# A GNN layer on one core: edges sorted by an on-chip bitonic sort, with the edge sums and the node stage rebuilt

**Profile.** One profiled execution on the slowest core, in us unless ns is written; L12 is line 12 of the kernel. 1 busy time (PEld: TensorE's weight loads), 2 busy tenths in 40 slices (PEclk: granted clock), 3 DMA queues, 4 the chain that ended last, 5 costly groups with the idle time before them and its releaser, 6 DMA issues. The chain is left out here.

```text
span 4065.9 us, 74562 instructions
## 1 busy us (share of the span) xinstructions
PE 3277.7 (81%) x19479; PEld 2542.8 (63%) x19479; DVE 3359.2 (83%) x9808; ACT 1783.3 (44%) x4229; POOL 2837.1 (70%) x2286
## 2 busy tenths in 40 slices
PE   4366666666666399999999999999999999958777
PEld 4366655665566277777777777777777777733333
DVE  9877777777777499999999999999999999965554
ACT  4355555555555344444444444444444444432222
POOL 4377777777777778888888887888888888621110
PEclk9999999999999699999999999999999999978888
DMA  0022222222222244444444444444444444311111
GB/s 34 8 76 72 72 75 75 72 72 75 75 73 72 73 120 119 124 121 122 123 119 124 119 125 118 124 119 125 118 125 120 123 121 122 100 42 52 56 54 51
DMA packets 305267, 377.11 MB, mean 93 GB/s; under 512 B 181342, under 2 KB 190485, under 8 KB 305113
## 3 DMA queue, kind: packets, MB, share of 16 engines
q0 software_dynamic: 243264, 260.27, 24.4%
q1 hardware_dynamic: 48124, 89.99, 7.2%
q10 hardware_dynamic: 13850, 26.51, 2.5%
HBM read 295.68 MB, written 79.20 MB: 92 GB/s over the span
## 5 line engine op out<-in xcount | busy, mean ns | idle before, releaser
L938 PEld LDWEIGHTS ps_sum<-hot,msg 125*128 125x128 f32 x9600 | 1202.6, 192 | 535.6 <-DVE msg L1028 268.7
L834 POOL DMA_INDIRECT got<-table,dst x800 | 1170.2, 1463 | 369.9 <-POOL dst L831 186.0
L938 PE MATMUL ps_sum<-hot,msg 125*128 125x48 f32 (+1 forms) x9600 | 1177.1, 273 | 109.8 <-DVE msg L1028 109.8
L534 POOL DMA_INDIRECT sorted<-rows,place x800 | 954.0, 1192 | 275.5 <-issue 270.0
L924 PE MATMUL ps_w<-wf,hT 128*125 128x512 f32 x1600 | 854.5, 616 | 21.5 <-ACT hT L868 21.5
L877 ACT ACTIVATE vu<-got,erows 125x128 f32<-125x128 f32 x2400 | 723.0, 390 | 41.8 <-DMA got<-table,dst 41.8
L609 PE MATMUL p_h<-wf,fT 21*125 21x128 f32 x1600 | 409.4, 432 | 383.7 <-ACT rows L557 370.0
L609 PEld LDWEIGHTS p_h<-wf,fT 21*125 21x125 f32 x1600 | 352.9, 321 | 421.5 <-issue 232.5
L1015 DVE TENSOR_TENSOR wb<-ps_w,bias 125x512 f32<-125x512 f32 x800 | 546.3, 683 | 25.7 <-PE ps_w L924 16.8
L1026 DVE TENSOR_TENSOR msg<-wb,got 125x256 f32<-125x256 f32 x800 | 498.7, 623 | 3.8
L868 ACT COPY hT<-ps_h 128x500 f32<-128x500 f32 x200 | 115.1, 575 | 767.9 <-PE ps_h L915 767.9
(11 more groups left out here) (210 smaller groups left out, 4600.8 us busy)
## 6 DMA issues: line engine op xcount, KB each, us to landing
erows<-sorted SPq DMA_DIRECT2D x200, 261.7 KB
sorted<-rows,place POOLq DMA_INDIRECT x800, 3.4
got<-table,dst POOLq DMA_INDIRECT x800, 5.8
x_t<-in_x ACTq DMA_DIRECT2D x50, 250.0 KB
table<-table_rows ACTq DMA_DIRECT2D x50, 250.0 KB
x<-in_x SPq DMA_DIRECT2D x25, 500.0 KB
out<-x SPq DMA_DIRECT2D x25, 500.0 KB
fT<-in_edge_attr SPq DMA_DIRECT2D x200, 39.1 KB
```

The source lines that it names most:

```text
L534: pool.indirect_dma_start(a["sorted"], bass.IndirectOffsetOnAxis(ap=place[gr.slot][:, t:t + 1], axis=0), rows[gr.slot][:, t, :], None).the ...
L834: pool.indirect_dma_start(got[gr.slot][:, t, :, :].rearrange("p b c -> p (b c)"), None, a["table"], bass.IndirectOffsetOnAxis(ap=dst4[gr.s ...
L938: last = nc.tensor.matmul(acc[:, cols, :].rearrange("p b w -> p (b w)"), m[:, b, :], o[:, t, hots, :].rearrange("p b w -> p (b w)"), start ...
```

**Timings so far.**

- median of three runs: 4067.68 us (4062.52 to 4068.84)
- profiled execution, span: 4065.9 us, 74562 instructions
- busy over the span: PE 81%, DVE 83%, POOL 70%, ACT 44%
- DMA: 377.11 MB, mean 93 GB/s
- last scatter issued on POOL: at 1393 us

**Reference program.**

```python
# idx_i = src, idx_j = dst, f_ij = edge_attr_20, rcut_ij = edge_weight, r_ij = edge_attr_3
x = layernorm(x)                                                # in the first call below
xs = x[:, :C] @ (W_in2f_s / np.sqrt(C))
xv = jnp.einsum('nci,cf->nfi', x[:, C:].reshape(n, C, 3), W_in2f_v) / np.sqrt(C)
sj = xs[idx_j]
vj = xv[idx_j]
u = r_ij / jnp.linalg.norm(r_ij, axis=-1, keepdims=True)
Yv = Y1_SCALE * u
o0a = sj * Y0
o0b = jnp.einsum('efi,ei->ef', vj, Yv) / np.sqrt(3.0)           # the dot product
s2 = jnp.stack([o0a, o0b], axis=-1).reshape(e, 2 * F)
ova = sj[:, :, None] * Yv[:, None, :]
ovb = vj * Y0
v2 = jnp.stack([ova, ovb], axis=2)
h = shifted_softplus(f_ij @ Wf1 + bf1)
W = (h @ Wf2 + bf2) * rcut_ij[:, None]
m_s = s2 * W[:, :2 * F]
m_v = (v2.reshape(e, 2 * F, 3) * W[:, 2 * F:4 * F, None]).reshape(e, 6 * F)
agg = jax.ops.segment_sum(x_ij, idx_i, num_segments=n)          # x_ij: m_s, m_v (and parts that no output reads)
S = agg[:, :2 * F] @ (W1_s / np.sqrt(2 * F))
V = jnp.einsum('nmi,mc->nci', agg[:, 2 * F:8 * F].reshape(n, 2 * F, 3), W1_v) / np.sqrt(2 * F)
S = shifted_softplus(S) @ (W2_s / np.sqrt(C))
V = jnp.einsum('nci,cd->ndi', V, W2_v) / np.sqrt(C)
# the whole:
x = x + gnn(layernorm(x), ...)       # the above, S and V side by side
x = x + ffn(layernorm(x))            # features of 16 columns, three layers 160 wide, one-hot results
```

**Change tried.** The edges are no longer counted, placed and scattered. `src` and the edge's number form one key; the 128 x 1024 keys go through a bitonic sort in 17 stages, min and max on VectorE, with transposes through TensorE for the steps across partitions. The last steps of the late stages are left out (`LEFT`), so the order is approximate inside a block of 512. Beside the sort, ScalarE and TensorE build the table in one pass, and edge rows of 32 numbers go to DRAM unsorted. `sum_edges` takes 196 groups of 512: GpSimd gathers the edge rows by sorted number and then the table rows; the softplus is computed there; ScalarE copies the bias into four PSUM banks ahead of the multiplication by `Wf2`, which adds to it; the dot product is one product on ScalarE and two multiply-adds on VectorE. The window is 44 nodes. In `finish` the loops are unrolled, node sums are read in place, the third layer needs no transposition, and the residual is added on VectorE into the buffer that is stored, so that loads do not wait for stores. The diff is cut to its core:

```diff
+T = 128
 TPG = 4
-GE = TPG * P
-NG = E // GE
-NT = N // P
-WIN = 48
+GE = TPG * T
+NG = -(-E // GE)
...
+WIN = 44
...
+ONE, RCUT, UNIT, DST = NRBF, NRBF + 1, NRBF + 2, NRBF + 5
+ROW = 32
...
-def setup(nc, a, keep):
-def count_edges(nc, a, keep):
-def place_edges(nc, a, keep):
+def prepare(nc, a, keep):
...
+        STAGES = range(1, SORT_BITS + 1)
+        ACROSS = range(FREE_BITS + 1, SORT_BITS + 1)
...
+        LEFT = {10: 1, 11: 2, 12: 2, 13: 3, 14: 3, 15: 4, 16: 5, 17: 9}
...
+        FINISH_AT = (4, 13, 26, 38, 51, 64, 75, 85, 92, 103)
...
+        TILES_AT = (16, 16, 20, 22, 25, 27, 30, 33, 36, 39, 41, 45, 47, 49, 49)
...
+            def settle():
+                dve.wait_ge(s_keys, plan.n)
+
+            def exchange(lo, hi, out_lo, out_hi):
+                sorted_step(nc.vector.tensor_tensor(out_lo, lo, hi, ALU.min))
+                sorted_step(nc.vector.tensor_tensor(out_hi, lo, hi, ALU.max))
+
+            def pairs(t, bit):
+                v = t.rearrange("p (a h w) -> p a h w", h=2, w=1 << bit)
+                return v[:, :, 0, :], v[:, :, 1, :]
...
+            def step(bit, halves):
+                finish_batch()
+                old, new = key[now[0]], key[1 - now[0]]
+                settle()
+                for h in range(2 if halves else 1):
+                    at = slice(512 * h, 512 * h + 512) if halves else slice(0, FREE)
+                    exchange(*pairs(old[:, at], bit), *pairs(new[:, at], bit))
+                    if halves:
+                        plan.half_done[h] = plan.n
+                now[0] = 1 - now[0]
...
+            for stage in STAGES:
+                low = LEFT.get(stage, 0)
+                if stage in ACROSS:
+                    hand_over()
+                    top = stage - 1 - FREE_BITS
+                    finish_batch()
+                    for h in range(2):
+                        got = from_turn(h)
+                        at = slice(512 * h, 512 * h + 512)
+                        new = key[1 - now[0]]
+                        settle()
+                        lo, hi = pairs(got[:, :], top)
+                        beside = pairs(aside[:, at], top)[1]
+                        sorted_step(nc.vector.tensor_copy(beside, hi))
+                        settle()
+                        exchange(lo, beside, *pairs(new[:, at], top))
+                        plan.half_done[h] = plan.n
+                    now[0] = 1 - now[0]
+                    plan.turns += 1
+                    for bit in range(top - 1, -1, -1):
+                        step(bit, halves=bit == 0)
+                    hand_over()
+                    finish_batch()
+                    first, second = from_turn(0), from_turn(1)
+                    new = key[1 - now[0]]
+                    settle()
+                    sorted_step(nc.vector.tensor_copy(aside[:, 512:FREE], second[:, :]))
+                    settle()
+                    exchange(first[:, :], aside[:, 512:FREE], new[:, 0:512], new[:, 512:FREE])
+                    plan.half_done[0], plan.half_done[1] = plan.n - 1, plan.n
+                    now[0] = 1 - now[0]
+                    plan.turns += 1
+                    bits = range(FREE_BITS - 2, low - 1, -1)
+                else:
+                    bits = range(stage - 1, low - 1, -1)
+                for bit in bits:
+                    step(bit, halves=bit == low and stage >= FREE_BITS)
+                if stage == SORT_BITS:
+                    break
+                t = key[now[0]]
+                settle()
+                if stage + 1 < FREE_BITS:
+                    v = t[:, :].rearrange("p (a w) -> p a w", w=4 << stage)[:, :, 1 << stage:3 << stage]
+                    sorted_step(nc.vector.tensor_scalar(v, v, -1.0, None, ALU.mult))
+                else:
+                    for h in range(2):
+                        v = t[:, 512 * h:512 * h + 512]
+                        by = sign[:, 7 + h:8 + h] if stage + 1 == FREE_BITS else sign[:, stage - FREE_BITS:stage - FREE_BITS + 1]
+                        sorted_step(nc.vector.tensor_scalar(v, v, by, None, ALU.mult))
+                        plan.half_done[h] = plan.n
...
+                if i == 26:
+                    sp.wait_ge(s_unit, 3)
+                    sp.dma_start(a["pay"].rearrange("(p j) r -> p j r", p=C), pay[:, :, :]).then_inc(s_pay_out, 16)
+                if i == 40:
+                    sp.wait_ge(s_pay_out, 16)
+                    sp.wait_ge(s_zeros, 1)
+                    sp.dma_start(keep["node_sums"][:, :, :].rearrange("p b n -> p (b n)").rearrange("p (a z) -> p a z", z=ZERO),
+                                 zeros[:, :].unsqueeze(1).to_broadcast([C, 4 * NP // ZERO, ZERO])).then_inc(s_cleared, 16)
...
+            for i in range(NT):
+                drained.wait(pool, i)
+                pool.dma_start(a["table"][i * P:(i + 1) * P, :], table_rows[i % ROWS][:, :]).then_inc(s_tab[i % ROWS], 16)
...
+            def turn_keys():
+                n = turns[0]
+                for h in range(2):
+                    count, at = ready[n, h]
+                    pe.wait_ge(s_keys, count)
+                    for b in range(4):
+                        last = nc.tensor.transpose(ps_key[n % 2][h][:, b * C:(b + 1) * C],
+                                                   key[at][:, (4 * h + b) * C:(4 * h + b + 1) * C], ident[:, :])
+                    last.then_inc(s_turn, 1)
+                turns[0] += 1
...
+            for made in TILES_AT:
+                for i in range(at, made):
+                    turn(i)
+                    if i:
+                        project(i - 1)
+                at = made
+                turn_keys()
...
 def sum_edges(nc, a, keep):
...
+                def fetch(gr):
+
+                    wait(ids_made, gr.it)
+                    wait(dot_made, gr.it - 4)
+                    wait(hot_made, gr.it - 4)
+                    wait(pay_turned, gr.it - 2)
+                    for t in range(TPG):
+                        pool.indirect_dma_start(pay[gr.slot][:, t, :], None, a["pay"],
+                                                bass.IndirectOffsetOnAxis(ap=ids4[gr.slot][:, t:t + 1], axis=0)
+                                                ).then_inc(s_pay[gr.slot], 16)
+
                 def gather(gr):
 
                     wait(msg_made, (gr.it - 4) * TPG + 3)
-                    pool.wait_ge(s_rows[gr.slot], gr.use * 16 + 16)
+                    pool.wait_ge(s_pay[gr.slot], gr.use * 64 + 64)
                     pool.sem_inc(s_gate, 1)
-                    pool.tensor_copy(dst4[gr.slot][:, :], rows[gr.slot][:, :, DST]).then_inc(dst_made.sem, 1)
-                    wait(dst_made, gr.it)
                     for t in range(TPG):
                         pool.indirect_dma_start(got[gr.slot][:, t, :, :].rearrange("p b c -> p (b c)"), None, a["table"],
-                                                bass.IndirectOffsetOnAxis(ap=dst4[gr.slot][:, t:t + 1], axis=0)
+                                                bass.IndirectOffsetOnAxis(ap=pay[gr.slot][:, t, DST:DST + 1].bitcast(I32), axis=0)
                                                 ).then_inc(s_got[gr.slot], 16)
 
-                def dots(gr):
-
-                    wait(vu_made, gr.it)
-                    wait(msg_made, (gr.it - 2) * TPG + 3)
-                    pool.tensor_tensor(dot2[:, :, :], vu[:, :, 0, :], vu[:, :, 1, :], ALU.add).then_inc(dot_half.sem, 1)
-                    wait(dot_half, gr.it)
-                    pool.tensor_tensor(dot[gr.slot % 2][:, :, :], dot2[:, :, :], vu[:, :, 2, :], ALU.add).then_inc(dot_made.sem, 1)
...
+                    if gr.later(3):
+                        fetch(gr.later(3))
                     if gr.later(2):
                         gather(gr.later(2))
-                    if gr.later(1):
-                        dots(gr.later(1))
-                over(pool, k, NG, 2, body)
+                over(pool, k, NG, 3, body)
...
+                def softplus(gr):
+
+                    z = hT[gr.slot % 2]
+                    h_made.wait(act, gr.it)
                     w_made.wait(act, (gr.it - 2) * TPG + 3)
-                    nc.scalar.copy(hT[gr.slot % 2][:, :], ps_h[:, 0:GE]).then_inc(h_done.sem, 1)
-
-                def turn(gr):
+                    nc.scalar.activation(z[:, :], ps_h[:, :], ACT.Abs).then_inc(abs_made.sem, 1)
+                    nc.scalar.activation(z[:, :], z[:, :], ACT.Exp, scale=-1.0).then_inc(exp_made.sem, 1)
+                    exp_made.wait(act, gr.it)
+                    nc.scalar.activation(z[:, :], z[:, :], ACT.Ln, scale=0.5, bias=keep["half"][:, 0:1]).then_inc(log_made.sem, 1)
...
+                def first_products(gr):
...
+                        last = nc.scalar.activation(dot[gr.slot % 2][:, t, :], got[gr.slot][:, t, 1, :], ACT.Copy,
+                                                    scale=pay[gr.slot][:, t, UNIT:UNIT + 1])
...
+                def seed(gr, t):
+
```

(218 more changed lines are left out.)

997 lines of the change are left out of this document (366 added, 631 removed).

**Effect.** Run time went down by 29.6%.

The changed kernel takes 2862.55 us (2853.19 to 2866.34, four runs) against 4066.24 us (four runs of the kernel before): 1204 us less, a ratio of 0.7035 with a 95% interval of 0.7021 to 0.7049. The forecast was 3220 us, range 3050 to 3400: the direction held, the size did not.

The account below looks back on a forecast made before the run. The prediction took GpSimd's indirect issues to set the edge stage, the largest term: sort and table 320 + edge stage 2470 + node stage 430 = 3220 us, range 3050 to 3400.

Parts of the forecast that it names:

- the saving at 1080: Ordering the edges, about 1400 us before: dropping the counting and scatters for a sort and table build saves about 1080 us.
- The front was put at 320 us: Sort and table build at the start: sort with sign flips and 15 transposes 260 us, stretched to 320 by the table.
- The sort's own price: Sort on VectorE: 124 compare steps of two 512-column operations, about 1.4 us a step, 175 us.
- the table build beside the sort: First stage: building the table beside the sort may stretch the stage from an estimated 260 us to 320.
- 1568 issues take 2410 to 2650 us: Edge stage: GpSimd issues eight indirect transfers for each of 196 groups, at 1.54 to 1.69 us each.
- sets this stage, which grows from 2160 to about 2470: Edge stage: GpSimd's indirect issues set its time, about 2470 us, and the gain of the other engines is lost.
- the forecast's lower price: GpSimd, edge stage: 1.54 us an indirect issue, from the old scatter's 1192 ns plus 0.34 us idle.
- The upper price: GpSimd, edge stage: 1.69 us an indirect issue, from the old gather with its idle time but without the cast's.
- the bias addition: Edge stage: VectorE loses this 546 us of work, part of what would bring it under 9 us a group.
- The node stage was put at 430 us: Last stage, about 505 us before: loads no longer wait for stores (148.5 us), but TensorE, busy 363 of 466 us, limits it.
- The feared second pass: Edge stage: a group wider than its 44-node window forces another pass over all edges, about 5690 us; chance of slower 0.04.

**Why the prediction was right in direction and wrong in size.**

**The main cause of the gain is the new front: 1400 us of counting and placing became 385 us of sorting and table building.** That is 1015 of the 1208 us between the two profiled spans. The new front was not run alone; the figure is read from the two profiles. The forecast put the saving at 1080, so this part was right in kind. Of the old front it named only GpSimd's 800 scatters. They did set the pace of the placing, where GpSimd waited 270.0 us in its own gaps and 5.5 for VectorE, but they were not the whole story: with each group's four scatters replaced by one plain transfer and all places still computed, the old kernel took 3737.08 us in place of the 4070.03 that it took unchanged beside it. Some 333 us of the 1015 hang on issuing scatters; the rest needed the 185 us of counting, and the ranking and looking up on VectorE, 4.37 us for each of 200 groups, to go as well.

**The front was put at 320 us and took 385.** The sort's own price was right: the min and max operations of the 124 steps cost 176 us (104 of each at 0.69 us on 512 columns, 40 of each at 0.42 us on 256), where 175 was forecast. What was put too low is the waiting: the forecast gave 60 us to the table build beside the sort. VectorE's waits, and then the longest of ScalarE, in the changed kernel's first 385 us (total us, times, longest):

```profile
DVE aside L399 <- PE ps_key L611: 60.0, 7, 53.2
DVE rstd L304 <- ACT std L552: 43.2, 6, 27.2
DVE aside L386 <- PE ps_key L611: 32.6, 6, 28.8
```

```profile
ACT junk L537 <- DMA x_t<-in_x: 122.6, 26, 47.6
```

TensorE takes the table's tiles and the sort's transposes in one fixed order; ScalarE waits 122.6 us for rows of `x`, TensorE waits for ScalarE, and the sort waits for its transpose. The loads of `x` go through one queue with three transfers of 12.5 MB, which took 45.5, 33.7 and 54.2 us and landed at 69.8, 180.6 and 280.3 us. ScalarE's three longest waits for `x`, 29.5, 28.9 and 47.6 us, ended at 72.0, 182.5 and 282.5, each some 2 us behind one of these. That these transfers hold the loads back is read from the trace and was not tried.

**The step that failed is the edge stage, and in it the price of an indirect transfer: "1568 issues take 2410 to 2650 us", so that GpSimd "sets this stage, which grows from 2160 to about 2470".** The stage took 2120. The count was right, and GpSimd is one of the two engines that set the pace. The price was wrong: 1.54 to 1.69 us with its gap, taken from transfers over 125 partitions, where the change moves 128. An issue over 128 took 0.99 us on average (0.944 in the median) and 0.29 of gap, 1.28 us, so that 1568 make about 2010. Put back to 125 partitions, with all else as changed, it took 1.26 us on average (1.21 in the median) and 0.29 of gap, 1.55 us, which is the forecast's lower price, and the kernel took 3458.61 us, 596 more. The upper price came from the old gather, where the last of each group's four took 2.15 us and the others 1.21 to 1.29; over 125 partitions in the changed kernel the average gather was back at 1.25, and what slowed that last one is open.

The Trainium skill, "DMA: Bandwidth & Descriptors", section "Why a DMA increments its semaphore by 16 and not by 1", says that a transfer is split over the largest number of engines, up to 16, that divides the outermost size on both of its sides. By that rule, as an estimate, it would be 5 engines for 125 partitions and 16 for 128. No run here read the number of engines; what the traces show is 204704 packets for 91808 in that queue, and 1.21 us for 0.944 an issue.

**The other omission: the forecast named VectorE and GpSimd for this stage and gave TensorE no price.** Yet the change moves the hidden layer's product there, and TensorE's own pace is 10.41 us a group, measured with two of a group's four gathers left out (2815.66 us, TensorE busy throughout). GpSimd's eight issues take 10.26 us plus a wait for TensorE. Each cut alone gave next to nothing, 3 us on TensorE and 47 on GpSimd; both together gave 273 us (2589.85). So taking the bias addition (546 us) and the slowed products off VectorE brought the stage no faster pace: VectorE fell from 95 to 78% busy, and TensorE and GpSimd between them still needed 10.66 us a group. GpSimd had been full before as well, though 81% busy: of 1900 us it waited 0.8 us for another engine, and the rest of its idle time stood between instructions of its own.

The Trainium skill, "Perfetto Trace Analysis", section "Identifying the Most-Contended Engine", says that matmul busy time is no good measure of how close TensorE is to its roofline, the most that it could do. No run here tests that: TensorE's 98.5% was near the truth, with a pace of its own of 10.41 in 10.66 us. What it did not tell is that GpSimd stood right behind: with a quarter of TensorE's instructions left out the kernel took 2859.19 us, as before.

**The node stage was put at 430 us and took 353.** The forecast saw the wait go, 148.5 us of VectorE's waiting for loads, and then let TensorE's old busy time, 363 of 466 us, limit the gain to 76, though the diff cuts that busy time. The third layer's lines before (groups by shape: its products, then the turning back):

```profile
L1381 PE MATMUL ps_l<-h,l 128*4 128x500 f32 x150 | 102.3, 841 | 0.9 <-ACT h L1311 0.8
...
L1392 PE MATMUL ps_y<-ident,yT 4*125 4x4 f32 x200 | 25.8, 248 | 0.7 <-ACT yT L1304 0.7
```

and after:

```profile
L1289 PE MATMUL ps_y<-l,h 128*125 128x4 f32 x600 | 68.3, 249 | 1.2 <-ACT h L1221 1.2
```

128.1 us became 68.3, and TensorE's busy time in the stage 315 us. The rebuilt stage alone, in the kernel before, gave 147 us (3922.6).

**The feared second pass did not come:** each group's issues appear once, 784 for 196 groups of four, so no group of the approximate order was wider than its window.

**What to carry to other kernels.**

Price an issue from a row with the same partition count, and prefer 128 to 125: here that is 0.27 us of each of 1568 issues on an engine without slack. An engine's busy share leaves out the gaps between its own instructions, so ask what it waited for before calling it idle. When work is taken off the busiest engine, price every other engine of that stage too, with what the change adds to it; a stage with two engines within 2.5% of each other pays only when both are cut. Where a stage waits on one engine's queue, look for what stands right behind it before the whole stage is credited to that queue.

**What was not expected of the hardware.**

An indirect transfer over fewer partitions was dearer: 1.21 us for 125 against 0.944 for 128, with rows of 128 bytes and of 2048 alike.

VectorE was slow where GpSimd's additions ran beside it. In the kernel before, a 256-column product took 0.42 us, and up to 2.05 where it fell on them: of those from 1600 to 3400 us, 168 overlapped an addition and took 1.25 us on average, and none of the 508 others took over 0.43. In the changed kernel, without these additions, the average was 0.413. VectorE in order of time (start, us), and then GpSimd in the same microseconds:

```profile
2510.66 0.42 DVE L1026 TENSOR_TENSOR msg<-wb,got 125x256 f32<-125x256 f32 x1
...
2512.39 2.04 DVE L1026 TENSOR_TENSOR msg<-wb,got 125x256 f32<-125x256 f32 x1
2514.35 1.38 DVE L1027 TENSOR_TENSOR msg<-wb,dot 125x128 f32<-125x128 f32 x1
```

```profile
2512.84 1.29 POOL L842 TENSOR_TENSOR dot<-vu 125x512 f32<-125x512 f32 x1
2514.31 1.27 POOL L844 TENSOR_TENSOR dot<-dot,vu 125x512 f32<-125x512 f32 x1 [0.18 <-POOL dot L842]
```

In the placing stage of the old kernel TensorE's granted clock was 0.98 of 2.4 GHz in one profile and 0.53, near the lower level of 1.2 GHz, in the profile taken with the new node stage. The same window, with the same work, in the latter:

```profile
185.00:1400.00 1215.00, 807.78 (x4600) 721.65 (x4600) 851.22 (x4193) 670.85 (x1050) 955.96 (x801) 0.53 0.29 72
```

It takes the same 1215 us: off the path, about half the clock cost nothing that these records show.
